# Filler matmuls in front of TensorE's waits removed from a four-layer gated cross-attention kernel

## The edit

The table of filler counts becomes empty, so that `spare` issues nothing at any of its calls. The waits, the other matmuls, their order and all other engines stay as they are.

```diff
-SPARES = (
-    (
-        0, 0, 4, 4, 12, 1, 0, 0, 1, 0, 0, 0, 3, 0, 0, 0, 0, 0, 0, 0, 0, 0, 2, 0, 0, 0, 1, 0, 0, 0,
-        0, 0, 0, 0, 0, 0, 0, 0, 2, 0, 1, 0, 0, 0, 0, 4, 0, 0, 2, 0, 4, 1, 0, 1, 0, 0, 4, 0, 0, 0,
-        0, 0, 0, 1, 1, 0, 4, 0, 0, 0, 0, 0, 0, 4, 4, 4, 0, 3, 2, 3, 0, 4, 0, 8, 2, 0, 0, 0, 0, 0,
-        0, 2, 0, 0, 1, 0, 0, 4, 3,
-    ),
-    (
-        0, 2, 0, 0, 3, 0, 0, 1, 0, 0, 2, 0, 3, 1, 0, 4, 4, 0, 2, 2, 1, 0, 0, 0, 0, 0, 1, 1, 0, 1,
-        0, 0, 0, 0, 0, 0, 0, 2, 2, 0, 0, 0, 0, 3, 0, 0, 2, 0, 0, 2, 2, 0, 0, 1, 1, 0, 0, 0, 0, 1,
-        0, 2, 1, 4, 0, 0, 0, 0, 0, 0, 4, 4, 0, 0, 8, 1, 6, 0, 8, 0, 2, 0, 4, 0, 1, 0, 2, 0, 2, 0,
-        0, 0, 6,
-    ),
-)
+SPARES = ((), ())
```

## The program it belongs to

```python
x = x + jnp.tanh(g_xattn[0]) * _L0_xattn_ref(_layernorm(x, axis=-1), ctx_1024, ctx_1024, mask, ...)  # 16 heads of 8
x = x + jnp.tanh(g_ffn[0]) * _L0_ffn_ref(_layernorm(x, axis=-1), ...)    # 8 experts, top 2, and 2 shared
x = x + jnp.tanh(g_xattn[1]) * _L1_xattn_ref(...)                        # 16 heads of 8, biases
x = x + jnp.tanh(g_ffn[1]) * _L1_ffn_ref(...)                            # attention of 8 heads x 64, gated values
x = x + jnp.tanh(g_xattn[2]) * _L2_xattn_ref(...)                        # mLSTM, 4 heads
x = x + jnp.tanh(g_ffn[2]) * _L2_ffn_ref(...)                            # quantised linear, conv, silu, linear
x = x + jnp.tanh(g_xattn[3]) * _L3_xattn_ref(...)                        # one head of 128, feed-forward, 2 norms
x = x + jnp.tanh(g_ffn[3]) * _L3_ffn_ref(...)                            # 16 experts, top 4 by groups, shared
```

## Baseline

| | before |
|---|---|
| median of 3 runs | 338.24 us (337.67 to 338.56) |
| span of the profiled execution (its time; the page gives no other) | 334.8 us, slowest core (324.8 to 334.8 us over the cores) |
| TensorE matmul busy | 280.9 us (84%) |
| TensorE weight load busy | 201.4 us (60%) |
| VectorE busy | 217.9 us (65%) |
| ScalarE busy | 170.3 us (51%) |
| mean granted clock, core 5 (slowest) | 0.953 |
| mean granted clock, core 1 (fastest) | 0.983 |

### Profiler output for the unedited kernel

One profiled execution on the slowest core, in us unless ns is written; L12 is line 12 of the kernel. 1 busy time (PEld: TensorE's weight loads), 2 busy tenths in 40 slices (PEclk: granted clock), 3 DMA queues, 4 the chain that ended last, 5 costly groups with the idle time before them and its releaser, 6 DMA issues.

```text
span 334.8 us, 6439 instructions; the slowest of 8 cores (324.8 to 334.8 us)
## 1 busy us (share of the span) xinstructions
PE 280.9 (84%) x2460; PEld 201.4 (60%) x2460; DVE 217.9 (65%) x717; ACT 170.3 (51%) x482; POOL 20.0 (6%) x30
## 2 busy tenths in 40 slices
PE   0679999989998899999969799789878787878676
PEld 0433445668775445577758698676746345666466
DVE  3337556699976665575964764133677877679984
ACT  1432676324235685577956785615453224434940
POOL 3000000000000000000000000000022100021000
PEclk9985599999999999999987999999979999997999
DMA  7999200000000000033874654641000000000001
GB/s 162 319 344 343 89 0 2 2 0 1 2 0 0 2 1 2 2 104 61 222 178 114 139 161 129 131 131 26 2 0 2 1 0 0 2 0 1 0 2 31
DMA packets 39693, 22.68 MB, mean 68 GB/s; under 512 B 33776, under 2 KB 37104, under 8 KB 39408
## 3 DMA queue, kind: packets, MB, share of 16 engines
q1 hardware_dynamic: 39664, 22.29, 24.6%
HBM read 16.25 MB, written 6.03 MB: 67 GB/s over the span
## 4 chain that ended last, share of the span: by engine, by line
PE 47%; DVE 27%; DMA 9%; ACT 8%; issue 4%; POOL 2%; SPq 2%; POOLq 0%; ACTq 0%; DVEq 0%
PE banks L338 5%; PE banks L402 5%; DMA w_sb<-weights 4%; PE banks L457 4%; PE banks L541 4%; PE banks L288 4%; ACT PP L814 3%; DVE nm L1157 3%; PE banks L335 2%; DMA gt<-sel_d 2%; PE banks L496 2%; PE banks L349 2%; PE banks L568 2%; DMA gt<-mix_d 1%; POOL mv L1721 1%
## 5 line engine op out<-in xcount | busy, mean ns | idle before, releaser
L814 ACT ACTIVATE PP<-banks,nm 128x128 f32<-128x128 f32 x196 | 55.1, 387 | 23.7 <-DVE nm L1157 13.7
L1157 DVE TENSOR_REDUCE nm<-banks 128x4 f32<-128x512 f32 (+1 forms) x50 | 33.0, 676 | 33.0 <-PE banks L338 29.2
L402 PE MATMUL banks<-w_sb,PP 128*128 128x128 f32 x192 | 31.4, 294 | 8.0 <-ACT PP L821 4.8
L288 PE MATMUL banks<-identb 128*128 128x256 bf16 x196 | 34.8, 285 | 2.3 <-ACT PP L972 0.9
L402 PEld LDWEIGHTS banks<-w_sb,PP 128*128 128x128 f32 x192 | 23.2, 150 | 16.1 <-ACT PP L821 6.6
L1721 POOL TENSOR_TENSOR mv<-mv,half 128x2 f32<-128x2 f32 x20 | 14.2, 709 | 271.0 <-DVE mv L1054 271.0
L288 PEld LDWEIGHTS banks<-identb 128*128 128x128 bf16 x196 | 18.4, 104 | 14.7 <-issue 8.2
L821 ACT ACTIVATE PP<-banks 128x512 f32<-128x512 f32 (+1 forms) x34 | 20.6, 616 | 6.3 <-PE banks L402 5.2
L457 PE MATMUL banks<-w_sb,qk 128*128 128x128 f32 x160 | 21.8, 277 | 0.7 <-DVE qk L1312 0.7
L457 PEld LDWEIGHTS banks<-w_sb,qk 128*128 128x128 f32 x160 | 20.0, 192 | 1.6 <-DVE qk L1312 1.2
L338 PE MATMUL banks<-qk,gs 32*128 32x512 f32 x64 | 20.9, 733 | 0.0
(11 more groups left out here) (283 smaller groups left out, 562.3 us busy)
## 6 DMA issues: line engine op xcount, KB each, us to landing
w_sb<-weights SPq DMA_DIRECT2D x1, 5599.0 KB, 32.1
w_sb<-weights SPq DMA_DIRECT2D x1, 2764.5 KB, 14.6
va<-v_d SPq DMA_DIRECT2D x4, 512.0 KB, 4.3
o_d<-oa SPq DMA_DIRECT2D x8, 256.0 KB, 3.5
va<-o_d SPq DMA_DIRECT2D x4, 512.0 KB, 4.2
pv_d<-PP SPq DMA_DIRECT2D x4, 256.0 KB, 2.9
oa<-pv_d SPq DMA_DIRECT2D x4, 256.0 KB, 3.9
v_d<-PP SPq DMA_DIRECT2D x2, 512.0 KB, 4.3
```

The source lines that it names most:

```text
L288: pe.matmul(bank(k, n)[:, cols(c, T)], identb[:, :], bc(identb[:, :], 1, G), start=True, stop=True, skip_group_check=True)
L402: e = pe.transpose(bank(k, 2)[:, cols(j)], P[k][:, 512 * (u % 2) + 128 * j:][:, 0:128], ident)
L814: e = act.activation(P[k][:, 512 * (u % 2) + 128 * j:][:, 0:128], bank_[:, cols(j)], ACT.Exp, bias=nm[k][:, m:m + 1])
L1157: e = dve.tensor_reduce(m, b3(scores[:, 0:maps * 128], maps), AX.X, ALU.max, negate=True)
```

## Measured

Run time went up by 4.0%.

The kernel without fillers takes 348.83 us (median of 4 runs, 345.77 to 349.88) against 338.40 us before (337.67 to 339.30): slower, ratio 1.040 with a 95% interval of 1.034 to 1.046. The profiled execution's span is 348.0 us on its slowest core, core 7 (339.5 to 348.0 us over the cores), after 334.8 us.

A forecast was written before the change was run, and what follows sets the result against it. The prediction took TensorE to bound the kernel, busy for 84% of the span with 47% of the chain of waits. Sum: 338.2 - 6 (fillers) + 10 (clock) = 342 us, range 331 to 354 us.

The forecast's parts named there:

- The direction: Whole kernel: slower by 1.2%, with chance 0.58 for slower, 0.10 for within 0.3%.
- the loss in clock: TensorE, slowest core: idle time left by the fillers lowers the granted clock, costing 10 us of time.
- the fillers' own time: TensorE's fillers on the chain of waits: at most 11.7 us, half counted, 6 us gained.
- The added time at half clock: Slowest core: 5 or 6 new clock drops, some longer than 3.4 us, 20 us in all.
- five or six short falls of 3.4 us: Slowest core: 5 or 6 new clock drops of 3.4 us, some longer, 20 us in all.
- the places named: New drops where fillers are dense: 12 to 24, 48 to 72, 228 to 288 us, TensorE 55 to 70% busy.
- 264 to 268 us: Stretch about 55% busy that kept clock 1.00 before, taken to show that not every gap costs a drop.
- The price of a microsecond at half clock: From cores 1 and 5 before: 20 us more at half clock cost 10 us, about 0.5 us for each.
- The slowest core has the early drop already: Core 5 before already stood at 0.50 in 24 to 36 us; new drops were expected where fillers are dense.
- The way to the other side: New gaps too short to lower the clock; 6 us or more return, 332 us; faster by over 0.3%: chance 0.32.

## Review

### Why the prediction came out as it did

**The main cause.** Taking all 196 fillers out made the kernel 3.1% slower in the medians (338.40 to 348.83 us; ratio 1.040, 1.034 to 1.046) because TensorE's clock stands at 1.2 instead of 2.4 GHz for longer: in the mean over the cores 30.4 us instead of 8.1 us in the first 50 us, and 43.1 us instead of 13.1 us behind 200 us. The matmuls common to both kernels were busy for 261.8 us before and 281.8 us after on the slowest cores. With the first 31 fillers alone put back, the early half-clock time fell to 10.1 us and the mean core's last VectorE instruction came 5.4 us earlier; with the last 92 alone, the late one fell to 13.5 us and 7.8 us came back, of the 13.2 us that the mean core lost. That it is the clock and not the fillers as such shows between cores of one kernel: with only 20 early fillers put back, six cores reached a fixed VectorE instruction at 45.1 to 46.4 us, and the two whose clock fell at 23.6 and 23.8 us reached it at 52.5 and 53.2 us.

The Trainium skill, "TensorE: Matmul & The Clock Gate", section "What's actually happening", says that the default state is throttled and that activity releases the throttle. This case's trace agrees: on core 7 without fillers four 512-column matmuls took 2.08 us at 18.7 us, ahead of every clock entry, against 1.13 us for the same four on core 0 with fillers, where the clock record's first entry is the rise to 2.4 GHz at 18.8 us, behind TensorE's first matmuls.

**The direction was right.** The forecast said that the loss in clock outweighs the fillers' own time, 342 us in a range of 331 to 354 us. It was 348.8 us: the right side, inside the range, but 10.4 us of loss where some 4 us were forecast. The term that was clearly mis-sized is the loss in clock; the other, the fillers' own time, was measured only in part.

**The fillers' own time, put at 6 us for all 196, was measured only for the 73 in the middle.** The forecast took half of the 11.7 us that the chain of waits gave the fillers. Between about 46 and 200 us, where the clock hardly changed, the kernel without fillers was 1.8 us faster (155.0 to 153.2 us). With only these 73 out the mean core's span was 3.3 us shorter over several executions (331.5 to 328.3 us), and its last VectorE instruction 1.5 us earlier in the profiled one. A filler covers a wait that would stand there without it: the 12 fillers at 20 us ended 0.74 us before ScalarE let TensorE go on. What the fillers of the two ends cost by themselves wasn't separated from what they give, so whether 6 us was right stays open.

**The added time at half clock, put at 20 us, is about 52 us.** It is 52.4 us on the slowest core, and in the mean 22.3 us at the start and 30.0 us behind 200 us. The forecast counted five or six short falls of 3.4 us. At the start every core has a stretch of 23.9 us or more (counting the time ahead of the first entry), where before one core of eight had one of 17.1 us. Behind 200 us there are 6.4 stretches a core instead of 3.6, most of the new ones 6.8 us long, one of 10.2, one of 13.7 and two of 23.9 us. Of the places named, 12 to 24 and 228 to 288 us were the right ones; 48 to 72 us brought one fall of 3.4 us on six cores, and falls of 6.8 us at 307 to 322 us on every core had not been named. The forecast put TensorE at 55 to 70% busy in all these places without its fillers; the records of the other matmuls in the trace before give 53% in 12 to 24 us, 71% in 228 to 288 us, but 87% in 48 to 72 us. It also leaned on 264 to 268 us, where TensorE was 55% busy at full clock before. That was no guarantee: the same work ran on the slowest core without fillers at about 272.5 to 276.5 us, and the clock fell there at 274.6 us.

**The price of a microsecond at half clock, put at 0.5, is about 0.3 net of the fillers' own time.** At the start the mean core reached the fixed instruction 6.8 us later for 22.3 us more at half clock, 0.30; in the late part, behind about 200 us, it lost 8.1 us for 30.0 us, 0.27. These are what is left after the saving of the fillers that are gone. Between cores of one kernel, with the same fillers, the price is higher and near the forecast's: with all fillers, one core with 20.1 us at half clock reached the instruction at 52.2 us, the seven others, with 6.4 us in the mean, at 45.1 to 45.7 us, 0.49 for each; and in the late part two cores with 6.8 us at half clock took 122.0 and 123.3 us, two with 20.5 us took 129.2 and 129.4 us, 0.48 for each. Without fillers the cores differ by less, 0.36 and 0.24 for each by a straight line through the eight. The two ends together lost 14.9 us for 52.3 us more; at these prices the clock alone would cost 15 to 25 us, so the end fillers' own time is, as an estimate, anything from nothing to 10 us. The errors in amount and price partly cancelled: 20 x 0.5 = 10 us forecast, 52 x 0.28 = 15 us measured.

**"The slowest core has the early drop already" was right, but it hides a part of the loss at the start only.** Before, one core of eight falls at 23.4 us and is the slowest of the profiled execution. The slowest core without fillers, another one, reached the same fixed instruction only 2.7 us later (52.2 to 54.9 us), while the mean core lost 6.8 us there. The same single early faller appeared with the first 31 fillers back (52.8 us) and with both ends back (53.4 us). In the late part the slowest core lost more than the mean (12.7 against 8.1 us), so that its span rose by 13.2 us (334.8 to 348.0 us), as much as the mean core's last instruction. So this doesn't explain that the medians rose by 10.4 us only. A part of it is that the profiled execution before was a short one: its mean span over the cores was 330.0 us, against 331.0 us over 12 executions.

**The way to the other side, gaps too short to pull the clock down, held only in the middle.** Between 50 and 200 us the mean half-clock time was 2.6 us before, 3.8 us without fillers and 5.5 us with just those 73 left out. Leaving out just those 73 gave 333.8 us against 338.3 us, a ratio of 0.988 (0.979 to 0.997).

### What to carry to other kernels

Judge a filler by the clock behind it, place by place: put the fillers of one stretch back alone and compare the same instructions' start on every core, since one core may already carry the fault. Here 20 fillers in three gaps gave 4.8 us in the profiled execution (5.1 us in the mean over cores and executions), 92 late ones 7.8 us (7.0), and 73 others cost 1.5 us (3.3). Take the price of time at half clock from cores of one kernel, where the fillers are the same; between two kernels it is net of the fillers' own time (here 0.48 and 0.27 for the late part). Count from the first real matmul, as the wait for the context ended between 9.3 and 13.5 us. And read the level from matmul durations where the clock has no entry yet.

### What the runs showed of the hardware

- The profile shows a granted clock of 1.00 ahead of the first entry, also where matmuls run at half speed: 2.08 us instead of 1.13 us for four, with the first entry at 45.9 us on core 7 and at 46.9 us on core 6 of the kernel without fillers.
- Once low, the clock stayed low for long although TensorE was busy: on core 7 without fillers 11.52 of 12 us in 24 to 36 us and 12.00 of 12 us in 36 to 48 us, until the entry at 45.9 us. In that kernel it fell at 16.1 to 17.0 us on four cores and came back at 40.0 to 40.9 us on all four; with all fillers core 5 fell at 23.4 us and came back at 40.5 us. The other four cores without fillers had 2.4 GHz again only at 41.4 to 46.9 us. What sets the time of the return wasn't tried; the weight transfers end at about 38 us, and the work changes too.
- Putting TensorE to work before its first real matmul raised the clock early, at 9.0 to 16.0 us. It fell again at 14.3 to 21.7 us, and a fixed VectorE instruction at about 53 us came about 1 us sooner behind the first real matmul; device time gained nothing.
- Whether a core falls in the early gaps differs from core to core at the same program: one of eight with all fillers, one with the first 31, two with the first 20.
